# A decoder layer on eight cores: the order of the streamed attention weights, and where the kernel branches

**Profiler page.** How to read it: one execution, slowest core, us unless ns; L and a number is a source line. 1 busy time by engine, 2 the same in 40 slices (tenths; PEclk the granted TensorE clock), 3 DMA queues, 4 the chain that set the end, 5 groups by cost and what they waited for, 6 DMA issues and landing times.

```text
span 133.4 us, 2347 instructions; the slowest of 8 cores (129.4 to 133.4 us)
## 1 busy us (share of the span) xinstructions
PE 102.6 (77%) x976; PEld 62.6 (47%) x976; DVE 41.6 (31%) x118; ACT 27.8 (21%) x69; POOL 14.5 (11%) x32
## 2 busy tenths in 40 slices
PE   0699999999230375798878899898847957999991
PEld 0334443444020451284726495665523924955690
DVE  0400075065085010225353405253502142130252
ACT  0320101050147000101322313233210131143320
POOL 3010010000777700000000000000000000000050
PEclk9999999999955555558999999999997797699998
DMA  3967999999999999999999999999999999988002
GB/s 108 281 180 191 276 421 306 291 314 341 359 349 327 344 344 337 354 339 332 341 356 300 354 337 337 351 329 327 349 334 332 302 332 339 300 232 331 25 0 79
DMA packets 8162, 39.28 MB, mean 294 GB/s; under 512 B 1394, under 2 KB 1778, under 8 KB 4180
## 3 DMA queue, kind: packets, MB, share of 16 engines
q1 hardware_dynamic: 7440, 38.87, 88.5%
q10 hardware_dynamic: 708, 0.22, 0.9%
HBM read 38.82 MB, written 0.26 MB: 293 GB/s over the span
## 4 chain that ended last, share of the span: by engine, by line
PE 34%; issue 27%; DMA 25%; DVE 6%; POOL 3%; ACT 2%; DVEq 0%; SPq 0%; POOLq 0%
DMA weights<-stream 22%; PE bank L679 10%; PE bank L714 9%; PE bank L573 5%; PE bank L775 5%; PE bank L730 4%; DMA keep_u<-keep_mask 3%; DVE g_rows L511 3%; ACT g_turned L385 1%; POOL numbers L266 1%; PE bank L651 1%; PE bank L726 1%; ACT norm_rows L356 1%; DVE residual L559 1%; DVE numbers L441 0%
## 5 line engine op out<-in xcount | busy, mean ns | idle before, releaser
L679 PE MATMUL bank<-weights,ctx_tail_sb 128*32 128x128 f32 x512 | 20.2, 302 | 10.3 <-issue 8.6
L679 PEld LDWEIGHTS bank<-weights,ctx_tail_sb 128*32 128x32 f32 x512 | 15.4, 120 | 15.5 <-issue 13.7
L580 PE MATMUL bank<-w_sb 128*128 128x512 f32 x32 | 16.7, 680 | 4.5 <-DMA w_sb<-w 4.5
L580 PEld LDWEIGHTS bank<-w_sb 128*128 128x128 f32 x32 | 6.9, 221 | 12.8 <-issue 8.3
L714 PE MATMUL bank<-weights,k_turned 128*32 128x512 f32 x64 | 9.7, 663 | 3.7 <-DMA weights<-stream 3.7
L730 PE MATMUL bank<-prob_turned,vo_rows 128*128 128x128 f32 x64 | 11.8, 321 | 0.0
L775 PE MATMUL bank<-g_turned,q_turned 128*128 128x128 f32 x64 | 10.1, 307 | 2.1 <-ACT g_turned L385 2.1
L730 PEld LDWEIGHTS bank<-prob_turned,vo_rows 128*128 128x128 f32 x64 | 10.0, 227 | 1.4 <-issue 1.2
L775 PEld LDWEIGHTS bank<-g_turned,q_turned 128*128 128x128 f32 x64 | 9.1, 218 | 3.0 <-ACT g_turned L385 1.8
L326 POOL TENSOR_TENSOR x_lo<-x_turned,x_hi 128x256 fp32r<-128x256 f32 x2 | 1.5, 730 | 81.9 <-ACT x_hi L418 81.9
L528 DVE TENSOR_TENSOR score<-bank,bias_tail_sb 128x128 f32<-128x128 f32 x8 | 2.3, 291 | 24.3 <-PE bank L775 24.3
(11 more groups left out here) (102 smaller groups left out, 105.6 us busy)
## 6 DMA issues: line engine op xcount, KB each, us to landing
weights<-stream SPq DMA_DIRECT2D x30, 1024.0 KB, 24.3
w_sb<-w SPq DMA_DIRECT2D x4, 512.0 KB, 7.4
weights<-stream SPq DMA_DIRECT2D x8, 256.0 KB, 22.4
sp_mask<-sparse_mask SPq DMA_DIRECT2D x1, 1024.0 KB, 15.3
ffn_w<-ffn_weight SPq DMA_DIRECT2D x1, 1024.0 KB, 16.7
bias_tail_sb<-bias_tail SPq DMA_DIRECT2D x1, 512.0 KB, 20.5
x_rows<-x SPq DMA_DIRECT2D x1, 256.0 KB, 4.0
out<-gelu_rows SPq DMA_DIRECT2D x2, 128.0 KB, 1.8
```

The costliest lines, as they stand in the source:

```text
L580: mm = pe.matmul(mix_ps[c][:], w12_sb[:, d, 0, cols(c)], w12_sb[:, d, 1, :], start=d == 0, stop=d == DC - 1)
L679: mm = pe.matmul(dst[group_rows(j), 0:P], ctx_of[:, c, :], w[:, c, j, :], start=c == 0, stop=c == DC - 1)
```

**Old kernel.**

| what | value |
| --- | --- |
| median of three runs | 134.97 us (134.75 to 135.5) |
| span of the profiled execution, slowest core | 133.4 us (129.4 to 133.4 over the cores) |
| TensorE matmul busy | 102.6 us (77%) |
| VectorE, ScalarE, GpSimd busy | 41.6, 27.8, 14.5 us |
| read from HBM | 38.82 MB, 293 GB/s over the span |
| DMA, share of the span in the chain that ended last | 25% |
| PE from the branch to its first attention matmul | 38.23 to 45.37 us |
| granted TensorE clock, 42 to 60 us | 0.50 |
| granted TensorE clock, 60 to 100 us | 0.96 to 1.00 |
| granted TensorE clock, 100 to 118 us | 0.83, then 0.79 |
| TensorE busy, 100 to 110 us | 7.42 us |

**Reference program.**

```python
x = x + gelu(layernorm(x) @ ((w1, w2 product) * sparse_mask) + b2)      # 512 x 512
h = rmsnorm(layernorm(x), ln_weight)
q, k, v = h @ w_q.T, ctx @ w_k.T, ctx @ w_v.T                           # w_*: 4096 x 512, 8 MB each
score = softmax(where(mask, q @ k.T + position_bias, -inf))             # 32 heads, 128 x 128
x = layernorm(x) + (score @ v) @ w_out.T                                # w_out: 512 x 4096, 8 MB
x = x + layernorm(x) @ (ffn_weight + lora).T + ffn_bias                 # 512 x 512
```

**Change tried.** The order of the stream becomes k, q and v of all eight units, then eight output chunks. The turned values and the turned probabilities of all units stay on chip. An output chunk now holds 128 rows of the output weight (128 columns of x2) for half of the heads, so a block of 128 columns of x2 is finished after every second chunk; its statistics, its transposes and its share of the ffn product follow at once. The last two chunks still come in quarters. The input x, the last 32 context columns, the ln weight, the LoRA starts, the batch index and the mask come as one transfer; the two biases as one; the two LoRA matrices as one. The sparse mask is laid out on the host so that each partition reads 8 KB in a row. The ffn weight is loaded only after twelve stream chunks, and its preparation runs between the units. The flag is summed on TensorE, and each engine branches at once: TensorE after the first product, with k of unit 0 ahead of the attention input.

```diff
-    for n in range(chunks + 2):
-        order += [(kind, m) for kind, m in (("k", n + 1), ("q", n), ("v", n - 1), ("o", n - 2)) if 0 <= m < chunks]
-    return order
+    for n in range(chunks):
+        order += [(kind, m) for kind, m in (("k", n + 1), ("q", n), ("v", n)) if m < chunks]
+    return order + [("o", 2 * c + part) for c in range(blocks) for part in range(2)]
...
-            sp.dma_start(x_rows[:], x).then_inc(x_in, 16)
+            sp.dma_start(own_sb[:], own).then_inc(own_in, 16)
...
-            sp.dma_start(sp_mask[:], sparse_mask.rearrange("(c p) t -> p c t", p=P)).then_inc(sp_in, 16)
-            sp.dma_start(ctx_tail_sb[:].rearrange("p c k -> p (c k)"), ctx_tail).then_inc(ctx_in, 16)
-            sp.dma_start(ffn_w[:].rearrange("p c t -> p (c t)"), ffn_weight).then_inc(ffn_w_in, 16)
+            sp.dma_start(sp_mask[:].rearrange("p c t -> p (c t)"), sparse_mask).then_inc(sp_in, 16)
             for n in range(len(ORDER)):
+                if n == FFN_LOADS_BEFORE:
+                    sp.wait_ge(y_done, 1)
+                    sp.dma_start(ffn_w[:].rearrange("p c t -> p (c t)"), ffn_weight).then_inc(ffn_w_in, 16)
+                    sp.dma_start(lora_sb[0:RANKS].rearrange("r m t -> r (m t)"), lora_ab).then_inc(lora_in, 16)
...
-            step(pool.partition_all_reduce(flag_f, early_keep, P, bass.bass_isa.ReduceOp.max))
-            pool.tensor_copy(flag_i, flag_f).then_inc(flag_done, 1)
...
+                    pe.matmul(flag_ps[:, 0:1], mean_of[:], early_keep, start=True, stop=True).then_inc(flag_summed, 1)
...
+            def value_products(c, part):
+                if c >= 1:
+                    pe.wait_ge(vo_copied[part], c)
+                w = chunk("o", 2 * c + part).rearrange("p (i j t) -> p i j t", i=4, j=4)
+                for i in range(4):
+                    for j in range(fast.heads):
+                        mm = pe.matmul(vo_ps[part][group_rows(j), cols(i)], v_turned[:, 4 * part + i, group_rows(j)],
+                                       w[:, i, j, :], start=True, stop=True)
+                mm.then_inc(vo_done[part], 1)
+            def add_products(c, part):
+                pe.wait_ge(vo_copied[part], c + 1)
+                for i in range(4):
+                    mm = pe.matmul(x2_turn_ps[c % 2][:, 0:P], vo_rows[:, part, cols(i)], prob_turned[:, 4 * part + i, :],
+                                   start=False, stop=part == 1 and i == 3)
...
+            def fast_rest():
+                fast_units()
+                begin_x2(0)
+                value_products(0, 0)
+                value_products(0, 1)
+                add_products(0, 0)
+                for c in range(1, LAST):
+                    begin_x2(c)
+                    value_products(c, 0)
+                    add_products(c - 1, 1)
+                    value_products(c, 1)
+                    add_products(c, 0)
+                    rows_of_x2(c - 1)
+                    forward(c - 1)
+                begin_x2(LAST)
+                add_products(LAST - 1, 1)
+                rows_of_x2(LAST - 1)
+                last_value_products(0)
+                last_value_products(1)
+                add_last_products(0)
+                forward(LAST - 1)
+                for u in range(2, fast.units):
+                    last_value_products(u)
+                    add_last_products(u - 1)
+                add_last_products(fast.units - 1)
+                rows_of_x2(LAST)
+                forward(LAST)
```

More of the change, by code:

```diff
@@ L204, in f32, with is_fast @@
             return ap.bitcast(F32)
[L206 to L215, removed]
+        def is_fast(eng):
             eng.wait_ge(flag_done, 1)
@@ L421, in _ @@
+            few_keys = is_fast(act)
+            with act.If(few_keys):
+                rest(fast)
+            with act.Else():
+                rest(full)
         @block.vector
@@ new lines, in full_units, with split_x2 @@
+            def full_units():
+                mask_mix()
+                x1()
+                x1_plus_its_norm()
+                for u in range(full.units):
+                    g_rows_of(u)
+                    softmax(full, u)
+                mask_lora()
+                for c in range(DC):
+                    add_lora(c)
+                center_ffn()
+            def split_x2(c):
+                dve.wait_ge(x2_turn_copied, c + 1)
+                dve.tensor_copy(x2_hi[:, c, :], x2_turned[:, c, :]).then_inc(x2_hi_done, 1)
+                dve.wait_ge(x2_hi_done, c + 1)
+                dve.tensor_tensor(x2_lo[:, c, :], x2_turned[:, c, :], f32(x2_hi[:, c, :]), ALU.subtract).then_inc(x2_lo_done, 1)
@@ L569, in _ @@
+            few_keys = is_fast(dve)
+            with dve.If(few_keys):
+                rest(fast)
+            with dve.Else():
+                rest(full)
         @block.tensor
@@ L638, in rows_of_x2 @@
-            def rows_of_x2(i):
-                pe.wait_ge(x2_turn_copied, i + 1)
-                for c in (2 * i, 2 * i + 1):
-                    t = pe.transpose(x2_ps[i][:, cols(c)], x2_turned[:, c, :], ident[:])
-                t.then_inc(x2_rows_done, 1)
-            def forward(i, half, parts):
-                for a, w, copied in parts:
-                    pe.wait_ge(copied, half + 1)
-                    for c in (2 * half, 2 * half + 1):
-                        mm = pe.matmul(f_ps[i][:, 0:D // 2], a[:, c, :], w[:, c, half_of(i)],
-                                       start=c == 0 and a is x2_hi and w is ffn_w_hi,
-                                       stop=c == DC - 1 and a is x2_lo)
-                return mm
@@ new lines, in chunk, with attention_input @@
+                return weights[:, at % RING, :]
+            def attention_input():
+                pe.wait_ge(ones_done, 2)
+                pe.wait_ge(two_biases_in, 16)
+                pe.matmul(y_ps[:], ones_row[0:1, :], b2_row[0:1, :], start=True, stop=False)
+                pe.wait_ge(x_turn_copied, 1)
+                for c in range(DC):
+                    pe.wait_ge(mix_masked, c + 1)
+                    mm = pe.matmul(y_ps[:], x_turned[:, c, :], mix[:, c, :], start=False, stop=c == DC - 1)
+                mm.then_inc(y_done, 1)
@@ new lines, in center, with scores, fast_units @@
+            def center():
+                pe.wait_ge(ffn_summed, DC - 1)
+                pe.matmul(center_ps[:], mean_of[:], ffn_w_sum[:], start=True, stop=True).then_inc(center_done, 1)
+            def scores():
+                for c in range(DC):
+                    mm = pe.matmul(s_ps[:, 0:P], q_turned[:, c, :], g_turned[:, cols(c)], start=c == 0, stop=c == DC - 1)
+                    if c < DC - 1:
+                        frees(mm)
+                mm.then_inc(s_done, 1)
+            def fast_units():
@@ L722, in begin_x2 @@
-                def begin_x2():
-                    pe.wait_ge(acc_done, 1)
-                    for c in range(DC):
-                        pe.matmul(x2_turn_ps[c // 2][:, cols(c % 2)], acc[:, cols(c)], ident[:], start=c % 2 == 0, stop=False)
-                def add_unit(v, c):
-                    return pe.matmul(x2_turn_ps[c // 2][:, cols(c % 2)], vo_rows[:, cols(c)],
-                                     prob_turned[:, v % plan.prob_slots, :], start=False,
-                                     stop=v == plan.units - 1 and c % 2 == 1)
@@ new lines, in queried_keys @@
+                def queried_keys(u):
+                    pe.wait_ge(k_turn_copied, u + 1)
+                    if u >= 1:
+                        pe.wait_ge(g_copied, u)
+                    w = chunk("q", u).rearrange("p (c j t) -> p j c t", c=DC, j=4)
+                    for j in range(fast.heads):
+                        mm = pe.matmul(g_ps[group_rows(j), :], k_turned[:, u % 2, 0, group_rows(j)], w[:, j, :, :], start=True,
+                                       stop=True)
+                        if j < fast.heads - 1:
+                            frees(mm)
+                    used(1)
+                    mm.then_inc(g_done, 1)
@@ new lines, in fast_units @@
+                keys(0)
+                attention_input()
+                turn_keys(0)
+                for u in range(fast.units):
+                    if u + 1 < fast.units:
+                        keys(u + 1)
+                    queried_keys(u)
+                    if u + 1 < fast.units:
+                        turn_keys(u + 1)
+                    if u >= 1:
+                        turn_prob(u - 1)
+                    turn_queried_keys(u)
+                    values(u)
+                    if u == 0:
+                        turn_queries()
+                    if u >= 1:
+                        pe.wait_ge(s_biased, u)
+                    pe.wait_ge(g_turn_copied, u + 1)
+                    scores()
+                    turn_values(u)
+                    if u == 3:
+                        spread_bias()
+                        lora(0)
+                    if u == 4:
+                        lora(1)
+                        lora(2)
```

(155 more changed lines are left out.)

743 lines of the change are left out of this document (358 added, 385 removed).

**Outcome.** Slower: a run takes 4.4% more time than it did.

| | before | after |
| --- | --- | --- |
| median | 135.14 us (4 runs, 134.75 to 135.5) | 141.36 us (4 runs, 141.28 to 141.58) |
| ratio | 1 | 1.0436, 95% interval 1.0391 to 1.0481 |
| span of the profiled execution, slowest core | 133.4 us | 139.1 us |
| spans of the other cores | 129.4 to 132.9 us | 136.0 to 138.0 us |

The kernel became slower by 6.2 us. In some executions a few cores show a lower granted clock and the time is longer; every ratio given with an interval leaves these out. The median of the eight cores' spans in the profiled executions went from 131.8 to 137.8 us, so all cores became slower and not only the last one. From the page after: TensorE's busy tenths, the granted clock, DMA busy tenths and GB/s over 40 slices of 3.48 us.

The account below looks back on a forecast made before the run. The prediction took the kernel to be bound by its transfers, DMA full at about 340 GB/s. From 134.97 us it took 2 for the start, added 3.7 for the longer end, took 0.7 for the tail: 136.0 us, range 131.5 to 140.0.

Parts of the forecast that it names:

- the longer end of the new order: Output phase: third chunk from the end to last product takes 11.5 us, before 7.8 us, so 3.7 us more.
- The bytes stay the same, and the start gives back about 2 us: Stream start, slices three to five: merged small loads and 8 KB mask rows recover about 2 of 3.7 us; bytes unchanged.
- TensorE catches up with the stream anyway: TensorE against the weight stream: savings from earlier branch and moved ffn work lie off the path, no time counted.
- the sum: Whole kernel: 134.97 - 2 + 3.7 - 0.7 = 136.0 us, with the third chunk from the end landing at about 119.8 us.
- 11.5 us after the third chunk from the end: Output phase: value products, sums, transposes, forward parts, copy waits and eight quarters up to the last product, 11.5 us.
- About 0.7 us less behind the last product: Tail after the last product: a block of 128 columns has less to do, about 0.7 us less.
- the risk above: TensorE's clock: at half clock an output block of 4.6 us would take 9 us against 6.2 us of DMA.

**Why the prediction was wrong.**

The main cause of the measured outcome: the new order puts all of TensorE's work with the output weight behind the last unit's softmax. From the turn of the last probabilities to the last product that is 25.5 us on the slowest core, against 9.2 us in the old order, where the output chunk of each unit was used while the next units' chunks were still arriving. The softmax came only 10 us earlier, so the end came 6 us later. That TensorE's work there sets the end, and not the stream, the runs show from both sides, by their ratio to the kernel before on the same chip (the new kernel: 1.044). With 4.2 MB of the output weight not loaded the kernel took 142.15 us, ratio 1.044, so the stream does not set the end; with 3.6 us of value products moved into an idle gap ahead of the last probabilities it took 139.6 us, ratio 1.027, and with some 4.7 us of output products left out 139.3 us, ratio 1.022.

The forecast was slower, 136.0 us in a range of 131.5 to 140.0 us. It was slower, by 6.2 us in place of about 1 us, and outside the range. The sign came from a step that held, the longer end of the new order; its size did not.

**"The bytes stay the same, and the start gives back about 2 us."** The bytes and the rate at the start held: slices three to five (7 to 17 us) moved 297, 334 and 325 GB/s in place of 180, 191 and 276. The 2 us did not reach the end of the stream: over the cores the third chunk from the end landed 2.7 us earlier (medians 114.8 and 117.6 us), but the last quarter only 0.6 us earlier (123.1 and 123.7 us); why the last two chunks took longer was not tested. With the old order and the new loads the stream did not end earlier at all (124.0 us). And a stream that ends earlier helps only if TensorE is waiting for it, which in the new order it was not, so the 2 us should not have been subtracted.

**"TensorE catches up with the stream anyway."** This is the sentence that failed. It was true of the old order, where the last product with a quarter of the output weight began at 126.07 us, 0.9 us after that quarter had landed, and was carried to the new one unchecked. In the new order the last unit is done at 106 us (median of the cores), and each later block is 5.25 us of TensorE against 6.2 us of stream, so a lag of several us is not made up in four blocks. The third chunk from the end landed at 113.9 us on the slowest core, and TensorE came to it 6.9 us later, at 120.75 us; the sum had it there at 119.8 less the 2 us, 117.8 us. That is 3.0 us of the miss.

**What the lag is made of.** Three parts were seen. The ffn preparation between the units is worth about 3 us: without it the probabilities of the last unit came at 103.4 us in place of 106.4 and the kernel took 138.4 us (ratio 1.018). One piece of it, the subtraction of the mean on VectorE, stands in front of the last unit for 2.5 us. The stream sets part of the units' pace; with no preparation TensorE still waited 11 us for chunks. And the last unit's softmax leaves TensorE idle 3.2 us before it, of which 1.1 us is one instruction: the last scaling of the scores on VectorE took 1.44 us here and 0.35 us one unit earlier. It ran at 106.2 us together with GpSimd's subtraction for the low part of the ffn weight (106.20, 5.00 us for four). So it was on all eight cores of every profiled kernel with the new order, 1.43 to 1.45 us each time with that subtraction starting within 0.1 us; with the old order, where the subtraction runs before 50 us, the same instruction took 0.35 us on every core. The Trainium skill, "GPSIMD Engine Reference", section 8, says that GpSimd shares its SBUF interfaces with VectorE and contends with its instructions that have two SBUF inputs; the longer row agrees, though no run took the subtraction away.

**The wait for the LoRA weights** looks like the largest fault of the new trace, 4.7 us of an idle TensorE and half clock behind it. Removing it gained nothing: with that load moved to the front the kernel took 142.3 us (ratio 1.047). The units had been ahead of the stream there, and the wait for LoRA only stood in for the wait for the next chunk.

**"11.5 us after the third chunk from the end."** Of the right size: from 120.75 us to the last product's end at 133.18 us it was 12.4 us, 0.9 us more. The value products of a chunk and their sums took 1.0 us each, where the sum had 0.87 and 0.89 us from rows of the old kernel's chain of waits. The pairs of the last eight products took the 0.77 us of the old trace.

**"About 0.7 us less behind the last product."** It was 6.0 us against 5.8 us, so 0.9 us of the miss lies here: turned x2 is still copied, split, turned back, measured and scaled in a chain, and the shorter block saves little on instructions of 0.2 to 0.3 us. Together 3.0 + 0.9 + 0.9 = 4.8 us of the span; the other 0.6 us of the 5.4 us lies outside the profiled spans.

**The clock.** The forecast named half clock as the risk above. The clock did read 0.5 at 100 to 112 us on the slowest core, behind a gap of 2.7 us, and the two value products of the first block took 3.64 us in place of about 2.0; these 1.6 us are part of the 3.0 us above. The Trainium skill, "TensorE: Matmul & The Clock Gate", Part 1, says the default state is throttled and activity releases the throttle; that the low stretches follow gaps in TensorE's work, of 4.7 and 2.7 us, agrees with the rows. But the clock was not lower on the whole: from 20 us to the last sum its mean was 0.85 on the slowest core, against 0.86 before, and 0.89 against 0.88 in the medians of the cores. Nor does it part the two orders: from the last probabilities to the last sum all eight cores took 24.8 to 26.2 us, against 8.9 to 10.6 us before. No run held the clock up, so its share of the 6.2 us stays open.

**The rest of the change.** With the old order and the new loads alone the kernel took 139.8 us beside 135.9 us, because one to four cores of each execution had spans of 135.9 to 138.1 us; its median core, 132.2 us in the profiled execution, was no slower than before. In the new kernel every core is slower, 137.8 us in the median against 131.8 us, which the loads alone do not give. Whether they also cost the new order something is not shown: no run kept the new order with the old loads, and none took back the earlier branch or the flag on TensorE.

**What to carry to other kernels.**

When a stream of weights sets the pace, the work of each chunk should be spent while the next ones arrive. Before an order is changed, write down for both orders how much of the bottleneck engine's work can only start after the last unit's dependent chain, and add it to the time at which that chain ends; a shorter stream is worth nothing to an engine that is behind it. And a long wait in a trace is a cause only if the engine was not ahead of its other inputs: move the load and see whether a wait of the same size takes its place.

**What the runs showed of the hardware.**

- A core that waits longer near its end can lose more than the wait. With the old order and the merged loads one core waited 2.5 us for a quarter, its clock then read 0.5, its last pairs of products took 1.31 us in place of 0.77, and its span was 137.2 us where the seven others had 129.9 to 133.1 us. The kernel took 139.8 us, beside 135.9 us without the new loads. That the clock is the reason was not tested.
- One VectorE instruction on 128 x 128 float32 took 1.43 to 1.45 us in place of 0.35 us beside a GpSimd subtraction of 128 x 512 blocks that started within 0.1 us of it, on all eight cores of six kernels.
- Rows of 8 KB for the sparse mask and three merged loads in place of ten small ones raised the rate at 7 to 12 us from 198 to 322 GB/s. Which of the two did it was not separated, and over the cores the last quarter landed only 0.6 us earlier.
